# Top-32 attention by subtracting what was left over, in a gated cross-attention and mixture-of-experts kernel

## The chip, the cores and the metric

One core of a Trainium2 chip runs the whole kernel. The metric is device time in microseconds (us) from launch to end. Engines are named as in the profile: PE (TensorE), DVE (VectorE), ACT (ScalarE), POOL (GpSimd) and SP (SyncE, which here only starts DMAs).

## The reference, cut to what matters

There are 32 sequences of 128 text tokens with 128 features, and each has 77 context tokens. Cross-attention has 4 heads of 32 features. Only the 32 highest of the 77 scores of a row count:

```
scores = einsum('bthd,bghd->bhtg', Q, K) / sqrt(32)      # 32 x 4 x 128 x 77
topv, topi = top_k(scores, 32)
probs = softmax(topv)                  # over the 32 chosen alone
attn = zeros.at[..., topi].set(probs)  # the other 45 are zero
c_t = einsum('btg,bgd->btd', attn.mean(heads), x_vision @ Wv)
scale_in, shift_in = split(c_t @ W_film_in + b_film_in)   # and the same with _out
x = layernorm(x); x = x * (1 + mod * scale_in) + mod * shift_in
```

Behind that stand a long convolution over the tokens (a state-space layer, made into 128 Toeplitz matrices), a second modulation, a feed-forward block with GELU, and a layer that sends each token to two of eight experts. The change touches the attention alone.

## The kernel before, in words

**Stages.** About the first 48 us go to loads and to the convolution kernel, which DVE, POOL and ACT compute from the state-space parameters. Then comes the attention: 8 groups (`N = 8`) of 4 sequences (`GROUP = 4`). Behind it, from about 278 us, come the convolution, the feed-forward block and the experts.

**One group of the attention.** The 128 tokens lie on the partitions. ACT evicts the scores of one head of the 4 sequences from PSUM to `S` (`s_a`, one instruction of 128 x 308). DVE then picks the 32 highest of each row in four rounds (`topk_a`): in each round, for each of the 4 sequences, `max` finds the 8 highest of 77 and `match_replace` writes -3e38 (`PICKED`) over them in the copy `left`. The copies of even and odd heads are apart. After the first round DVE writes the negated row maximum to `neg_max`, and ACT makes `P = exp(S - max)` of all 77 values (`exp_a`, four instructions of 128 x 77). One head later, behind the first round of the next head, DVE keeps of `P` only what is marked as picked and sums it (`select_a`, four instructions with an accumulated sum). At the group's end DVE forms `share` = text weight / sum (`share_a`), and POOL multiplies `P` by it into `A` (`weights_a`). PE sums the heads of `A` while it transposes them (`attnT_a`), multiplies by `V` (`cT_a`) and by the modulation weights (`film_a`); ACT evicts each result (`attnTev_a`, `cTev_a`, `fo_a`), and POOL applies the inner modulation (`xin_a`).

**What runs beside it.** While DVE picks for group i, the other engines prepare group i + 1: DVE's statistics (`stats_a`) and mask row (`bias_a`), POOL's `rstd_a` and `affine_a`, ACT's `norm_a`, PE's transposes, projections and scores. They also finish group i - 1.

**Order.** Each engine's order is written out by hand in `dve_a`, `pool_a`, `act_a` and `pe_a`, and engines wait for each other by counting semaphores. Groups 0, 1 and 7 are written out; groups 2 to 6 are a hardware loop (`eng.Fori` in `steps_of`), and to it belong the small spacing instructions `apart` and `apart_pool`. After the last group PE's queue holds `rev_pe` (reversing the input in time), the transposed attention of group 7, and the convolution; `rev_pe(4)` and `rev_pe(5)` stand ahead of `attnT_a(N - 1)` and wait for DVE's `rev_low`, which stands behind `share_a(N - 1)` on DVE.

## Time and profile before

| | |
|---|---|
| median of 3 runs | 656.19 us (654.6 to 656.67) |
| the profiled execution | 653.95 us |
| its span, first to last instruction | 652.1 us |
| mean granted TensorE clock | 0.836 of full |
| busy: DVE / PE / POOL / ACT | 75% / 70% / 54% / 43% of the span |

Busy shares are of the whole span. A record's duration is from its start to the end of its writes; records of one engine can overlap, so the pitch from one start to the next, not the duration, is what an instruction costs in a dense row.

### The profile page before, as it was taken

Reading aid. Unit: us, or ns where it says so; the run is one execution under the profiler, and the core shown is the slowest. Engines: PE = TensorE matmul, PEld = TensorE weight load, DVE = VectorE, ACT = ScalarE, POOL = GpSimd, SP = SyncE. Lnnn points to the kernel's source line nnn. Section 1 sums busy time; section 2 is a strip of 40 time slices with the busy share of each in tenths; the row PEclk is TensorE's granted clock in tenths of the full one; section 3 lists DMA queues with packets and bytes.
Section 4 is the critical chain, followed back from the end, with each engine's and each line's share of the span. In section 5 each row is a group of like instructions: output and inputs, shape, how many; then the busy total and the mean of one; then the engine's idle time right before and its main releaser. Section 6 shows DMA issues by size and latency. Waiting matters only on the chain.

```text
span 652.1 us, 14465 instructions
## 1 busy us (share of the span) xinstructions
PE 457.6 (70%) x3710; PEld 339.8 (52%) x3710; DVE 486.5 (75%) x2923; ACT 277.7 (43%) x658; POOL 354.3 (54%) x438
## 2 busy tenths in 40 slices
PE   0426387968668486687755587798988987899930
PEld 0315374654526354346734465486767866777720
DVE  7948999999999999931247778776767777544448
ACT  5704343635335263421066455556353544344400
POOL 5999173564837453226334447657575775734420
PEclk9997567878777787976578897999999987999975
DMA  4000028438080000000160001212211222422146
GB/s 140 23 1 3 13 20 154 87 66 152 0 152 7 0 0 1 1 0 5 47 241 1 0 13 38 66 38 72 59 54 55 75 67 63 117 58 59 43 154 253
DMA packets 58741, 39.13 MB, mean 60 GB/s; under 512 B 40184, under 2 KB 52536, under 8 KB 58424
## 3 DMA queue, kind: packets, MB, share of 16 engines
q1 hardware_dynamic: 52912, 28.27, 17.8%
q0 software_dynamic: 4320, 8.92, 4.1%
q10 hardware_dynamic: 1448, 1.19, 0.7%
q8 instruction: 31, 0.51, 0.3%
q14 instruction: 30, 0.25, 0.1%
HBM read 26.22 MB, written 12.14 MB: 59 GB/s over the span
## 4 chain that ended last, share of the span: by engine, by line
DVE 37%; PE 31%; POOL 14%; issue 10%; ACT 4%; DMA 2%; DVEq 0%; POOLq 0%; SPq 0%; ACTq 0%
DVE top L388 9%; DVE left_odd L392 7%; DVE Y L392 6%; PE PS L1116 5%; PE PS L767 4%; PE PS L1104 3%; POOL rs L695 3%; POOL TOEP L1545 3%; DVE Y L408 3%; DVE X L1153 3%; PE PS L1099 3%; PE PS L1106 2%; POOL XS L914 2%; PE PS L1117 2%; PE PS L1105 2%
## 5 line engine op out<-in xcount | busy, mean ns | idle before, releaser
L1144 POOL DMA_INDIRECT YP<-TOEP x71 | 69.1, 974 | 64.2 <-DVE TOEP L1091 28.5
L1130 DVE SCALAR_TENSOR_TENSOR TOEP<-PS,TOEP 128x512 f16<-128x512 f32 x71 | 48.9, 689 | 61.5 <-ACT TOEP L1126 61.5
L445 PE MATMUL PS<-ident,Y 128*77 128x128 f32 x256 | 45.4, 359 | 47.1 <-POOL Y L434 47.1
L914 POOL DMA_INDIRECT XS<-XIN x64 | 62.9, 983 | 24.8 <-issue 19.5
L445 PEld LDWEIGHTS PS<-ident,Y 128*77 128x77 f32 x256 | 43.9, 210 | 49.3 <-issue 43.8
L1126 ACT ACTIVATE TOEP<-PS 128x512 f16<-128x512 f32 x71 | 42.3, 596 | 59.5 <-PE PS L1106 58.7
L1106 PE MATMUL PS<-TOEP 128*128 128x128 f16 x284 | 61.6, 231 | 0.0
L1104 PE MATMUL PS<-TOEP 128*128 128x128 f16 x284 | 61.1, 230 | 0.0
L1105 PE MATMUL PS<-TOEP 128*128 128x128 f16 x284 | 60.1, 226 | 0.0
L1116 PE MATMUL PS<-TOEP 128*128 x284 | 55.2, 275 | 6.3 <-DVE TOEP L1138 3.8
L695 POOL TENSOR_TENSOR rs<-mv,mhalf 128x4 f32<-128x4 f32 x24 | 34.1, 1422 | 38.4 <-DVE mv L687 34.5
L392 DVE MATCH_REPLACE8 Y<-top,Y 128x77 f32<-128x77 f32 x256 | 53.8, 218 | 0.0
L388 DVE MAX8 top<-Y 128x8 f32<-128x77 f32 x320 | 51.8, 220 | 0.0
L1117 PE MATMUL PS<-TOEP 128*128 x284 | 50.8, 219 | 0.0
L417 ACT ACTIVATE Y<-Y,neg_max 128x77 f32<-128x77 f32 x128 | 35.2, 348 | 29.1 <-DVE neg_max L395 29.0
L286 ACT ACTIVATE xl<-X,rs 128x128 f32 (+1 forms) x32 | 13.2, 481 | 76.5 <-POOL rs L272 45.0
L1085 ACT ACTIVATE TOEP<-PS 128x256 f16<-128x256 f16 x71 | 27.0, 381 | 40.9 <-PE PS L1077 39.4
L477 PE MATMUL PS<-WF,CT 128*128 128x512 f32 x64 | 44.2, 779 | 0.0
L392 DVE MATCH_REPLACE8 left_odd<-top,left_odd 128x77 f32<-128x77 f32 x192 | 40.3, 217 | 0.0
L767 PE MATMUL PS<-W,TOEP 128*128 128x128 f32 x256 | 37.1, 311 | 0.0
L1116 PEld LDWEIGHTS PS<-TOEP 128*128 128x128 f16 x284 | 27.7, 98 | 17.4 <-issue 9.1
L767 PEld LDWEIGHTS PS<-W,TOEP 128*128 128x128 f32 x256 | 35.2, 223 | 2.2 <-issue 2.2
(279 smaller groups left out, 1376.1 us busy)
## 6 DMA issues: line engine op xcount, KB each, us to landing
TOEP<-kpad SPq DMA_DIRECT2D x8, 1024.0 KB, 8.9
TOEP<-XS SPq DMA_DIRECT2D x71, 65.0 KB
TOEP<-in_E SPq DMA_DIRECT2D x2, 2048.0 KB, 10.9
FO<-YP SPq DMA_DIRECT2D x8, 512.0 KB, 6.7
X<-in_x SPq DMA_DIRECT2D x8, 256.0 KB, 6.5
out<-X SPq DMA_DIRECT2D x8, 256.0 KB, 3.0
YP<-TOEP POOLq DMA_INDIRECT x71, 2.3
XS<-XIN POOLq DMA_INDIRECT x64, 2.3
```

Source lines behind the costliest of these rows:

```text
L388: nc.vector.max(top[:, r, j, :], src).then_inc(st.max_done, 1)
L392: nc.vector.match_replace(l[:, j, :], top[:, r, j, :], src, PICKED).then_inc(repl_done, 1)
L445: last = nc.tensor.matmul(PS[0:G, 3, j * T:(j + 1) * T], A[:, h, j, :], ident[:, :], start=h == 0, stop=h == H - 1)
L695: nc.gpsimd.tensor_tensor(rst[:, 1, :], mvt[:, :, 1], mhalf[:, :], ALU.pow).then_inc(signal, 1)
L767: last = nc.tensor.matmul(o, hid[:, c, j * T:(j + 1) * T], W2[:, c, :], start=False, stop=c == CH - 1, skip_group_check=True)
L914: nc.gpsimd.indirect_dma_start(out=XS.ap(), out_offset=bass.IndirectOffsetOnAxis(ap=slots[:, s, n:n + 1], axis=0), in_=xrow[:, s, n % GROU ...
L1104: nc.tensor.matmul(o, w[0], x[0], start=False, stop=False, skip_group_check=True)
L1105: nc.tensor.matmul(o, w[0], x[1], start=False, stop=False, skip_group_check=True)
L1106: last = nc.tensor.matmul(o, w[1], x[0], start=False, stop=c == CH - 1, skip_group_check=True)
L1116: nc.tensor.matmul(o, h[0], E2s[:, bass.ds(e, 1), c, :], start=c == 0, stop=False, skip_group_check=True)
L1117: nc.tensor.matmul(o[:, D:], h[1], E2s[:, bass.ds(e, 1), c, 0:D], start=False, stop=c == CH - 1, skip_group_check=True)
L1144: nc.gpsimd.indirect_dma_start(out=YP.ap(), out_offset=bass.IndirectOffsetOnAxis(ap=dest[:, j:j + 1], axis=0), in_=ys[:, j % YS_RING, :], ...
```

## The change

- The pick on DVE stays, with the negated maximum now from `tensor_reduce` over the 8 of the first round instead of `tensor_scalar` over the first of them. All four rounds' maxima are kept (`top`).
- `select_a` goes. ACT makes two more sets of exponentials a head: `dropped_a` over `left` (picked places become exp(-3e38) = 0; four instructions of 128 x 77), and `chosen_a` over the 32 picked values (four of 128 x 32). POOL then subtracts, `P = P - exp(left)` (`drop_a`, one instruction of 128 x 308 a head), and DVE sums the chosen ones of all heads in one `tensor_reduce` (`share_a`, 128 x 16 from 128 x 512).
- `share_a`, the last `drop_a` and `weights_a` of a group move into the next group; `stats_a` moves behind head 0.
- The mask rows of groups 1 to 7 are made ahead of the attention (seven `tensor_scalar`, 97 x 308 to bf16), in the stretch in which DVE waits for POOL's last values of the convolution kernel.
- The loop is written out: all 8 groups are straight code, without `apart` and `apart_pool`.
- `left` has four copies; two use `W1g` and `W2`, so that `W1g` is computed, and `W2` loaded (now by SP), after the attention. Other scratch lies in `FO`.

```diff
-        def topk_a(eng, i, h):
...
-                    nc.vector.tensor_scalar(neg_max[:, h, :], top[:, 0, :, 0], -1.0, None,
-                                            ALU.mult).then_inc(st.neg_done, 1)
-                    if h:
-                        select_a(eng, i, h - 1)
+        def topk_a(eng, i, h, r):
...
+            if r == 0:
+                nc.vector.tensor_reduce(neg_max[:, h, :], best[:, 0, :, :], AX.X, ALU.max, negate=True).then_inc(st.neg_done, 1)
...
-        def select_a(eng, i, h):
-            wait(eng, st.exp_done, i, PER["exp"], (h + 1) * GROUP)
-            eng.wait_ge(repl_done_of[h % 2], ROUNDS * GROUP)
-            apart(eng, i)
-            for j in range(GROUP):
-                p = P[:, h, j, :]
-                nc.vector.scalar_tensor_tensor(out=p, in0=left[h % 2][:, j, :], scalar=PICKED, in1=p, op0=ALU.is_equal,
-                                               op1=ALU.mult, accum_out=total[:, h, j:j + 1]).then_inc(st.sel_done, 1)
...
+        def dropped_a(eng, i, h):
...
+                nc.scalar.activation(l[:, j, :], l[:, j, :], ACT.Exp,
+                                     bias=neg_max[:, h, j:j + 1]).then_inc(st.left_exp, 1)
+        def chosen_a(eng, i, h):
+            wait(eng, st.neg_done, i, H, h + 1)
+            wait(eng, st.picked, i, PER["exp"], (h + 1) * GROUP)
+            wait(eng, st.share_done, i, PER["share"], 1 - PER["share"])
+            for j in range(GROUP):
+                nc.scalar.activation(chosen[:, h, j, :].rearrange("p (r n) -> p r n", r=ROUNDS), top[:, h, :, j, :],
+                                     ACT.Exp, bias=neg_max[:, h, j:j + 1]).then_inc(st.top_exp, 1)
+        def drop_a(eng, i, h):
+            wait(eng, st.left_exp, i, PER["exp"], (h + 1) * GROUP)
+            wait(eng, st.exp_done, i, PER["exp"], (h + 1) * GROUP)
+            nc.gpsimd.tensor_tensor(P[:, h, :, :], P[:, h, :, :], left[h][:, :, :],
+                                    ALU.subtract).then_inc(st.dropped, 1)
...
         def share_a(eng, i):
-            wait(eng, st.sel_done, i, PER["exp"], H * GROUP)
+            wait(eng, st.top_exp, i, PER["exp"], H * GROUP)
+            nc.vector.tensor_reduce(total[:, :, :].rearrange("p h j -> p (h j)"),
+                                    chosen.rearrange("p h j n -> p (h j) n"), AX.X,
+                                    ALU.add).then_inc(st.share_done, 1)
...
         def dve_a(eng, i, has_prev, has_next):
+            topk_a(eng, i, 0, 0)
+            topk_a(eng, i, 0, 1)
+            if has_prev:
+                share_a(eng, i - 1)
+            topk_a(eng, i, 0, 2)
+            topk_a(eng, i, 0, 3)
             if has_next:
                 stats_a(eng, i + 1)
...
         def pool_a(eng, i, has_prev, has_next):
+            if has_prev:
+                drop_a(eng, i - 1, H - 1)
+                weights_a(eng, i - 1)
+            xb_a(eng, i)
             if has_next:
                 rstd_a(eng, i + 1)
+            v_a(eng, i)
+            drop_a(eng, i, 0)
+            drop_a(eng, i, 1)
+            if has_next:
                 affine_a(eng, i + 1)
...
             if has_prev:
                 xin_a(eng, i - 1)
...
+            drop_a(eng, i, 2)
 
         def act_a(eng, i, has_prev, has_next):
+            if has_prev:
+                chosen_a(eng, i - 1, H - 1)
+                dropped_a(eng, i - 1, H - 1)
+            chosen_a(eng, i, 0)
+            exp_a(eng, i, 0)
+            s_a(eng, i, 3)
+            exp_a(eng, i, 1)
             if has_next:
                 norm_a(eng, i + 1)
...
             link(nc.vector.tensor_tensor(kg["sa"], kg["sa"], kg["mag"], ALU.mult))
+            bias_a(dve, range(1, N))
             dve.wait_ge(st.kg_pool, KG_POOL)
...
             steps_of(act, act_a, (kernel_out,))
+            dropped_a(act, N - 1, H - 1)
+            chosen_a(act, N - 1, H - 1)
```

Behind `norm_a`, ACT's order in a group is now: `attnTev(i-1)`, `trev(i+1)`, `dropped(i,0)`, `cTev(i-1)`, `dropped(i,1)`, `qkvev(i+1)`, `vev(i+1)`, `chosen(i,1)`, `exp(i,2)`, `s(i+1,0)`, `dropped(i,2)`, `fo(i-1)` first half, `chosen(i,2)`, `fo(i-1)` second half, `exp(i,3)`, `s(i+1,1)`, `s(i+1,2)`.

## Rows read from the trace of the kernel before

**Rows 1.** The page: busy us and share by engine.

```profile
PE 457.6 (70%) x3710; PEld 339.8 (52%) x3710; DVE 486.5 (75%) x2923; ACT 277.7 (43%) x658; POOL 354.3 (54%) x438
```

**Rows 2.** Busy time by windows, one loop group and the last group: window, length, engines.

```profile
165.67:194.26 28.59, 19.70 (x104) 12.99 (x104) 27.69 (x248) 12.48 (x38) 16.49 (x23) 0.80 0.48 87
251.70:278.50 26.80, 17.12 (x68) 10.69 (x68) 26.51 (x231) 10.57 (x32) 7.41 (x6) 0.82 0.01 1
```

**Rows 3.** The chain that ended last, group 7, inside one head: start, us, what.

```profile
255.71 0.56 DVE top L388 x4
...
257.11 0.56 DVE top L388 x4
...
266.24 0.63 DVE Y L408 x8
```

**Rows 4.** Timeline of DVE between two groups: start, us, engine, line, operation.

```profile
136.80 0.25 DVE L424 RECIPROCAL share<-total 128x16 f32<-128x16 f32 x1
137.18 0.17 DVE L426 TENSOR_TENSOR share<-share,text_w 128x16 f32<-128x16 f32 x1
...
138.05 0.87 DVE L235 BATCH_NORM_STATS2 stats<-X 128x6 f32 x4
...
139.18 0.68 DVE L308 TENSOR_SCALAR bias_rows<-ctx_mask 97x308 bf16 x1
139.79 0.23 DVE L388 MAX8 top<-Y 128x8 f32<-128x77 f32 x1
```

**Rows 5.** Timeline of POOL at the same place.

```profile
137.43 2.25 POOL L434 TENSOR_TENSOR Y<-Y,share 128x1232 f32<-128x1232 f32 x1 [1.42 <-DVE share L426]
```

**Rows 6.** Line 395, the negated maximum: duration ns least/median/most, first and last start.

```profile
L395 DVE TENSOR_SCALAR neg_max<-top x32: 147/154/1031, 50.3 to 272.4; 128x4 f32<-128x4 f32 x32
```

**Rows 7.** DVE by lines, 49 to 279 us: busy us, mean ns, idle before.

```profile
L408 DVE SCALAR_TENSOR_TENSOR Y<-Y 128x77 f32<-128x77 f32 x64 | 11.8, 237 | 3.8 <-ACT Y L417 3.7 <-issue 0.2
...
L395 DVE TENSOR_SCALAR neg_max<-top 128x4 f32<-128x4 f32 x32 | 7.4, 232 | 0.0
```

**Rows 8.** Timeline of DVE in the experts stage: a reduction and the instruction behind it.

```profile
427.97 0.41 DVE L1138 TENSOR_REDUCE TOEP<-PS 128x128 f32<-128x256 f32 x1
428.30 0.14 DVE L1056 TENSOR_SCALAR V_next<-PS 1x8 int32<-1x8 f32 x1
```

**Rows 9.** Waits, 137 to 251 us: us in total, times, longest.

```profile
POOL idle_pool L226 <- ACT late_rows L484: 38.5, 4, 10.0
```

**Rows 10.** Timeline of ACT: four exponentials of 77 columns and what follows them.

```profile
173.37 1.09 ACT L417 ACTIVATE Y<-Y,neg_max 128x77 f32<-128x77 f32 x4
174.37 0.40 ACT L374 ACTIVATE Y<-PS 128x308 f32<-128x308 f32 x1
```

**Rows 11.** Timeline of POOL: one addition over 512 columns.

```profile
190.43 1.26 POOL L494 TENSOR_TENSOR XIN<-XIN,late_rows 128x512 f32 x1
```

**Rows 12.** Timeline of PE: transposing the attention, and two of the modulation's matmuls.

```profile
168.40 5.39 PE L445 MATMUL PS<-ident,Y 128*77 128x128 f32 x32 [6.65 <-POOL Y L434]
...
181.84 1.85 PE L477 MATMUL PS<-WF,CT 128*128 128x512 f32 x2
...
210.41 1.13 PE L477 MATMUL PS<-WF,CT 128*128 128x512 f32 x2
```

**Rows 13.** Timeline of DVE ahead of the attention.

```profile
19.53 3.43 DVE L1747 TENSOR_TENSOR TOEP<-TOEP 128x3072 f32<-128x3072 f32 x1
...
41.05 2.97 DVE L1778 TENSOR_TENSOR TOEP<-TOEP 128x1024 f32<-128x1024 f32 x1 [7.48 <-POOL TOEP L1548]
```

**Rows 14.** Timeline of POOL in the same stretch.

```profile
19.83 5.27 POOL L1548 TENSOR_SCALAR TOEP<-TOEP 128x128 f32<-128x128 f32 x2
```

**Rows 15.** The chain that ended last, at the end of group 7.

```profile
277.41 0.40 DVE Y L408 x4
...
279.45 3.75 PE PS L595 x4
283.20 4.19 PE PS L445 x32
```

More of the change, by code:

```diff
@@ L138, in build @@
         eps = sb("eps", [128, GROUP])
-        idle = sb("idle", [1, 1])
-        idle_pool = sb("idle_pool", [128, 4])
         taken = 0
@@ L164, in build @@
                 sb("left_odd", [128, GROUP, G])]
-        top = sb("top", [128, ROUNDS, GROUP, 8])
+        W1g = sb("W1g", [D, HID])
+        left += [w[:, 0:GG].rearrange("p (j g) -> p j g", j=GROUP)
+                 for w in (W1g[:, :], W2[:, :, :].rearrange("p c d -> p (c d)"))]
+        heads = FO[:, B - GROUP:B, :].rearrange("p j d -> p (j d)")
+        chosen = heads[:, 0:H * GROUP * K_TOP].rearrange("p (h j n) -> p h j n", h=H, j=GROUP)
+        top = heads[:, H * GROUP * K_TOP:2 * H * GROUP * K_TOP].rearrange("p (s r j n) -> p s r j n", s=H, r=ROUNDS, j=GROUP)
         neg_max = sb("neg_max", [128, H, GROUP])
@@ L202, in build @@
         S_ = {}
-        for name in """loads_first loads_kernel loads_skip kg_mag loads_mlp loads_moe x_loaded ctx_loaded bn_done consts kg_chain kg_pool kg_act
+        for name in """loads_first loads_kernel loads_skip kg_mag loads_mlp loads_w2 loads_moe x_loaded ctx_loaded bn_done consts kg_chain kg_pool kg_act
             kg_mm kern_out kern_skip kern_split kpad_written toep_loaded masks masks_clear v_moved rev rev_act rev_dve
             film_params gates_done rows_scaled xb stats_a rstd_a norm_a pool_a tr_a trev_a bias_ready qkv
-            qkvev scores S_ready max_done repl_done_even repl_done_odd neg_done exp_done sel_done share_done weights attnT
+            qkvev scores S_ready max_done repl_done picked neg_done exp_done left_exp top_exp dropped share_done weights attnT
             attnTev cT cTev film fo fi xin xin_last conv y_ready""".split():
@@ L210, in build @@
         st = type("Sems", (), S_)
-        repl_done_of = (st.repl_done_even, st.repl_done_odd)
         def sl(i):
             return bass.ds(i * GROUP, GROUP)
-        def apart(eng, i):
-            if not isinstance(i, int):
-                nc.vector.memset(idle[:, :], 0.0)
-        def apart_pool(i, k=0):
-            if not isinstance(i, int):
-                nc.gpsimd.tensor_tensor(idle_pool[:, k:k + 1], mhalf[:, 0:1], mhalf[:, 0:1], ALU.add)
         PER = dict(stats=GROUP, rstd=8, norm=GROUP, pool=7, tr=1, trev=1, bias=1, qkv=3, qkvev=3, scores=H,
-                   S=H, neg=H, exp=H * GROUP, share=2, weights=1, attnT=1, attnTev=1, cT=1, cTev=1, film=GROUP, fo=GROUP, xin=2, fi=GROUP)
+                   S=H, neg=H, exp=H * GROUP, share=3, weights=1, attnT=1, attnTev=1, cT=1, cTev=1, film=GROUP, fo=GROUP, xin=2, fi=GROUP)
         def mean_var(eng, src, mvt, signal):
@@ L303, in affine_a, with bias_a @@
                                     ALU.add).then_inc(st.pool_a, 1)
-        def bias_a(eng, i):
-            wait(eng, st.scores, i, H, 0)
-            nc.vector.tensor_scalar(bias_rows[0:97, :], ctx_mask[0:97, bass.ds(i * GG, GG)], -MASKED, MASKED,
-                                    ALU.mult, ALU.add).then_inc(st.bias_ready, 1)
+        bias_of = [FO[:, i * GROUP, :].bitcast(BF16)[:, 0:GG] for i in range(N - 1)] + [bias_rows[:, :]]
+        def bias_a(eng, groups):
+            for i in groups:
+                nc.vector.tensor_scalar(bias_of[i][0:97, :], ctx_mask[0:97, i * GG:(i + 1) * GG], -MASKED, MASKED,
+                                        ALU.mult, ALU.add).then_inc(st.bias_ready, 1)
         def tr_a(eng, i):
@@ L431, in weights_a @@
         def weights_a(eng, i):
-            wait(eng, st.share_done, i, 2, 2)
+            wait(eng, st.share_done, i, PER["share"], PER["share"])
+            wait(eng, st.dropped, i, H, H)
             wait(eng, st.attnT, i, 1, 0)
@@ L472, in film_a @@
             wait(eng, st.cTev, i, 1, 1)
-            last = min(i + 2, N - 1) if isinstance(i, int) else i + 2
+            last = min(i + 2, N - 1)
             wait(eng, st.qkvev, last, 3, 3)
@@ L568, in pe_a, with steps_of @@
             if has_next:
+                scores_a(eng, i + 1, 1)
                 scores_a(eng, i + 1, 2)
                 scores_a(eng, i + 1, 3)
-        def steps_of(eng, body, between=(), first=2, last=1):
-            for i in range(first):
-                body(eng, i, i > 0, True)
+        def steps_of(eng, body, between=()):
+            for i in range(N):
+                body(eng, i, i > 0, i < N - 1)
                 if i < len(between):
                     between[i]()
-            with eng.Fori(first, N - last) as i:
-                body(eng, i, True, True)
-            for i in range(N - last, N):
-                body(eng, i, True, i < N - 1)
         def rev_bank(g):
@@ L1478, in _ @@
                 load(i)
+            sp.wait_ge(st.dropped, N * H)
+            sp.dma_start(W2[:, :, :], t["W2"]).then_inc(st.loads_w2, 16)
             sp.wait_ge(st2.stage_clear, 2)
@@ L1606, in _ @@
             steps_of(pool, pool_a, (kernel_parts,))
+            drop_a(pool, N - 1, H - 1)
+            weights_a(pool, N - 1)
             moe_constants(pool)
@@ L1783, in _ @@
             steps_of(dve, dve_a)
+            share_a(dve, N - 1)
             dve.wait_ge(st2.prep_pe, 1)
```

101 lines of the change are left out of this document (54 added, 47 removed).

## The prediction

> **What bounds the kernel now.** I read the page's busy line first: DVE leads, with PE close behind [rows 1], but a share of the whole span says nothing about one stage. The windows do. In one group of the attention's loop DVE is busy for 27.69 of 28.59 us, PE for 19.7, POOL for 16.5 and ACT for 12.5 [rows 2]. So the attention, from 48.9 us (the first maximum at 50.3 [rows 6] less one round) to 277.41 [rows 15], is 228.5 us of DVE working nearly without a pause, and whatever leaves DVE's queue there shortens the kernel as long as the others keep up. The chain of waits shows the price of what stays: a round of 8 picks for 4 sequences takes 1.40 us, start to start [rows 3]. Four selects take 0.63 us on the same chain. A record is longer than the pitch (0.41 against 0.33 us for a reduction [rows 8]), so pitches are summed here and durations are not. A group's own length, by the terms below, falls from 28.6 to 4 x (4 x 1.40 + 0.10) + 1.2 + 1.13 = 25.1 us.
>
> **What DVE does afterwards, from first pick to last.**
> - Rounds: 8 groups x 4 heads x 4 rounds x 1.40 = 179.2 us, as before.
> - Negated maxima: 32. `tensor_scalar` costs a pitch of about 0.07 us when nothing disturbs it. A reduction over 32 elements does not occur. One over 256 has a pitch of 0.33 [rows 8], which is the upper end; 0.07 is the lower. I take 0.10, since nearly all of 0.33 should go with the count. That is 3.2 us (2.2 to 10.6).
> - `share_a`, seven of them inside the stretch. The sum over 512 elements is twice rows 8: 0.6, and 0.72 with the wait for its end (0.41 to 1.0). Reciprocal to multiply is 0.38 now, register work included [rows 4]; I take 0.35. The multiply blocks the next pick for 0.12. Together 1.2 us, so 8.4 us.
> - Statistics, seven of them: 138.05 to 139.18 is 1.13 us [rows 4], so 7.9 us.
> - Sum: 198.7 us where 228.5 stand, 29.8 less.
>
> **The same from what goes away.** Selects inside the stretch: 31 x 0.63 = 19.5. DVE's waits for ACT's exponentials ahead of a select: 3.8 [rows 7]. Negations behind POOL: 32 with a mean of 232 ns against a median of 154 make 2.5 [rows 6, 7]. Mask rows: 7 x 0.61 = 4.3 [rows 4]. Loop end, from the seam's 2.99 us less its work of 2.24: 0.75 x 5 = 3.8 [rows 4]. That is 33.9, against 7 x 0.7 for the new sum, 1.0 for reductions in place of negations, and 1.1 for the one set of statistics that used to stand ahead of the stretch. It leaves 26.9. The two ways differ by 2.9 us, which no single row names (the spacing instructions are in it). I take 29.3, near the direct sum, and keep 26.9 for the range.
>
> **Why some instructions were slow.** The mask row of a loop group starts at 139.18 and ends at 139.86, 0.18 us after POOL's multiply, which ends at 139.68 [rows 4, 5]; a negation took 1031 ns where the median is 154 [rows 6]. Both are `tensor_scalar`. The other way round, POOL's two `tensor_scalar` took 5.27 us under DVE's 3.43 us product of two tensors [rows 13, 14]. The Trainium skill, "SBUF — State Buffer", section "Who interferes with whom", states that DVE and GpSimd share a port pair under an exclusive lock, that `tensor_scalar` may take it, and that `tensor_reduce` on trn2 never does. The trace agrees for the first two, and no reduction in it lies under a long POOL instruction. By that rule all 2.5 us of negation stalls go; without it they could stay. A page also speaks against the edit: "VectorE: DVE Perf Modes", section "Rules for kernel authors", says of `tensor_reduce` on a hot path that it is the slowest DVE operation and that one should consider restructuring. By it the sum would be nearer the upper end of 10.6 us for the negations, 7.4 us more.
>
> **The start.** Seven mask rows, at some 0.2 us each when free, make 1.4 us on DVE, and DVE waits 7.48 us there [rows 13]. The cover is good, but POOL's chain ends that wait, and a mask row can hold POOL up as in rows 14: up to 1.4 us on the path. One set of statistics and one mask row leave the path ahead of the first pick, 1.3 us. Net 0. Without the cover it would be +1.4.
>
> **ACT, POOL and PE.** Four exponentials of 77 columns have a pitch of 1.00 us [rows 10]; four of 32 columns are taken at the same (0.8 to 1.0). So ACT gains 4 x (1.0 + 1.0) = 8 us a group: 20.5 of 25.1. It now blocks in order: `chosen(i,0)` stands ahead of all the exponentials and waits for the last round of head 0, 6.9 us into the group (four rounds, 0.1, 1.2). From there it has 18.5 us of work up to `chosen(i,3)`, so that one ends 1.3 us into the next group at best (25.1 + 0.3, and its own 1.0). `share_a` asks for it after two rounds, 2.9 us in. The slack is 1.5 us, and every wait of ACT on PE in between eats it. PE's transposes took 5.39 us in one group and 4.19 at the end [rows 12, 15]; one sequence's modulation took 1.85 us in one group and 1.13 in another [rows 12], 2.9 us over four. I therefore expect a stall in some groups: 0.3 us on average, over six groups 1.8 us.
> POOL gains 4 `drop_a` of 308 columns: from 0.56 (a quarter of 2.25 [rows 5]) to 1.0, below 1.26 for 512 [rows 11]; at 0.75 it is 3.0 us, so 19 of 25 with the spacing gone. Its longest wait, 9.6 us a group for ACT's evictions [rows 9], absorbs them. The order is the risk: `xin(i-1)`, `drop(i,2)`, `drop(i,3)` stand ahead of `weights(i)`, and late evictions delay all three.
>
> **The end.** Now four selects, reciprocal and multiply stand between the last pick and the share: 0.63 + 0.29 + 0.17 = 1.1 us. Then come `rev_low(0)`, `rev_pe(4)`, `rev_pe(5)` and the transposes, 4.6 us from the share to 283.20 [rows 15], and these stay. Afterwards ACT makes `dropped(7,3)` and `chosen(7,3)` in that order, 2.1 us, then DVE 0.72 + 0.29 + 0.17: 3.3. All of the added 2.1 us is on the path, since `rev_low` stands behind `share_a` on DVE. POOL's last `drop_a` ends inside it. `W1g` and the 256 KB of `W2` are not needed until the feed-forward block, with the whole convolution in between, which hides them; without that cover the load would cost its landing time, a few us. They cost 0.
>
> **Sum.** -29.3 + 1.8 + 2.1 + 0 = -25.4 us. Against the profiled execution's 653.95 us that is 628.5; that execution lies 2.2 us below the median of 656.19, so I forecast 630.8 for the median. Everything behind 278 us is the same code and only starts earlier.
>
> **Rivals.**
> - *The ring through ACT, PE and POOL sets the pace* (chance 0.2). With PE slow in most groups, ACT waits about 3 us longer than in my count and `share_a` 1.6 to 3 us longer a group. For: ACT's slack of only 1.5 us; the granted clock of 0.80 in a loop group [rows 2]. Against: ACT blocks until 6.9 us into the group anyway, so a delay of one group is not handed on. With 1.6 us x 6 it is 640; with 3 it is 649.
> - *Slower than before* (0.04). The place is `weights(i)`: late evictions of `fo(i-1)` push `xin`, two `drop_a` and `weights`, which makes `attnT(i)` and the next `fo` later still, and the delay is handed on. It decides once a group takes over 28.3 us, 3.2 us over my 25.1; at 30 us it adds 1.7 x 8 = 14, so 670.
> - *All of the gain and no stalls* (0.08): the direct sum, the lock gone, reductions at 0.07: 627.
> - *Written-out code is fed too slowly* (0.04). Against: the last group is straight code too, and with statistics (1.1) and a mask row (0.6) added its 26.8 us would be 28.5, the loop's pace [rows 2]. At 1 us a group, 638.
> - *My forecast* (0.64): 625 to 636 of its own.
>
> **Range and chances.** 623 to 643 holds the forecast, the free case, slow feeding and the near half of the ring's; the ring's far end and a loss are outside. About 2 us of 656 (0.3%) is what runs can tell from no change. Faster 0.93, same 0.02, slower 0.05.
>
> **What would show it.** Right: a group pitch of 25 to 25.5 us; no negation above 0.25 us; one 512-element reduction a group of about 0.6; `share_a` waiting for ACT by well under 1 us; from the last pick to the share 3.3 us. Wrong: DVE idle ahead of the sum for over 1.5 us a group with ACT named as releaser; POOL's `weights` later than 5 us into a group; first pick after 50.5 us; or a change of the convolution and experts by over 2 us.

## The result, and the profile of the changed kernel

The changed kernel takes 628.96 us (median of 4 runs, 626.04 to 629.27) where the kernel before takes 656.1 (4 runs, 654.6 to 656.67): 0.958 of it, with a 95% interval of 0.9547 to 0.9612. I had said 630.8, with 623 to 643. The profiled execution takes 629.27 us, 24.7 less than the 653.95 of before; my sum said 25.4. (Medians leave out an execution in a slower state, over 1.5% above the fastest of its kernel; there was one, 637.56 us in the repeat of the changed kernel further down.)

The page's busy line of the changed kernel, which answers to [rows 1]:

```profile
span 627.5 us, 14171 instructions
...
PE 446.3 (71%) x3710; PEld 335.5 (53%) x3710; DVE 462.8 (74%) x2630; ACT 334.4 (53%) x914; POOL 378.1 (60%) x455
```

DVE has 24 us less to do, ACT 57 more and POOL 24 more. The windows of two stretches of 25 us (window, length, then PE, weight load, DVE, ACT and POOL, and the granted clock) answer to [rows 2]:

```profile
75.00:100.00 25.00, 17.75 (x101) 12.63 (x102) 23.27 (x193) 19.91 (x72) 18.89 (x25) 0.79 0.50 80
175.00:200.00 25.00, 18.56 (x106) 12.97 (x104) 24.93 (x211) 20.02 (x73) 19.49 (x25) 0.86 0.19 37
```

In the second one DVE is busy for 24.93 of 25.00 us. It still sets the pace. In the first it is 1.73 us short of full. The waits of DVE from first pick to the last share (engine, what waited, releaser: sum, times, longest) say what for:

```profile
DVE total L426 <- ACT FO L414: 4.1, 3, 2.1
```

It is the sum of the chosen exponentials, which waits for ACT at three places: 1.66 us at 76.90, 0.41 at 227.17, and 2.08 at 250.18, behind the last pick. The other five sums wait for nothing.

DVE's timeline at a seam between two groups (start, us, engine, line, operation) answers to [rows 4, 8]:

```profile
100.51 0.18 DVE L387 TENSOR_REDUCE neg_max<-FO 128x4 f32<-128x32 f32 x1
100.61 0.65 DVE L378 MAX8 FO<-Y 128x8 f32<-128x77 f32 x4
...
102.00 0.68 DVE L426 TENSOR_REDUCE total<-FO 128x16 f32<-128x512 f32 x1
102.70 0.25 DVE L431 RECIPROCAL share<-total 128x16 f32<-128x16 f32 x1
102.99 0.41 DVE L433 TENSOR_TENSOR share<-share,text_w 128x16 f32<-128x16 f32 x1
103.33 0.65 DVE L378 MAX8 FO<-Y 128x8 f32<-128x77 f32 x4
...
106.11 0.86 DVE L226 BATCH_NORM_STATS2 stats<-X 128x6 f32<-128x128 f32 x4
106.89 0.36 DVE L229 BATCH_NORM_AGGREGATE mv<-stats 128x2 f32<-128x6 f32 x4
107.18 0.66 DVE L378 MAX8 FO<-Y 128x8 f32<-128x77 f32 x4
```

From start to start a negated maximum costs 0.10 us, the whole share 1.33 here (102.00 to 103.33), the statistics 1.07. The share's multiply is 0.41 us here and 0.17 at 228.18, where the next pick follows after 0.09; there the share costs 1.10 (227.17 to 228.27). Over the seven shares inside the stretch the cost is 1.09 to 1.54 us, 1.23 on average.

Put side by side, the two profiled executions give this account (us; "before" from [rows 6, 15] and the same view):

| | before | after | difference |
|---|---|---|---|
| first pick | 48.89 | 48.61 | -0.3 |
| first pick to last | 228.42 | 199.49 | -28.9 |
| last pick to the end of the share | 1.33 | 3.26 | +1.9 |
| share to the start of the convolution | 21.86 | 21.30 | -0.6 |
| convolution to the end | 351.64 | 354.86 | +3.2 |
| span | 652.14 | 627.52 | -24.6 |

The last difference does not come from the moved `W1g` and `W2`: the first matmul that reads `W1g` starts 32.3 to 32.4 us behind the start of the convolution before and after. It builds up in the experts stage, whose code did not change. Its windows, two of before and the same two of after, counted from each one's convolution:

```profile
460.00:500.00 40.00, 36.41 (x372) 29.78 (x370) 28.16 (x132) 18.08 (x39) 23.71 (x28) 1.00 0.21 59
...
550.00:600.00 50.00, 45.69 (x482) 36.13 (x482) 26.46 (x84) 19.41 (x41) 25.05 (x27) 0.96 0.27 75
```

```profile
432.20:472.20 40.00, 36.59 (x371) 30.47 (x370) 27.79 (x124) 18.05 (x38) 24.00 (x26) 0.96 0.22 61
...
522.20:572.20 50.00, 44.44 (x452) 34.97 (x453) 25.74 (x83) 19.39 (x42) 24.68 (x26) 0.90 0.26 72
```

PE has the granted clock (third number from the end) at 1.00 and 0.96 before, at 0.96 and 0.90 after, and got 30 matmuls less done in the last window. Over all the profiled executions of this study this part takes from 351.6 to 354.9 us, so 3 us between two single profiles do not show what an edit did. The three profiles of kernels with the old attention stand at the low end, though (351.6 to 352.6), and the eleven with the new one at 352.5 to 354.9; whether the change costs a us or two there is left open.

### The profile page after: what moved, and what is told of

The parts are those of the page before. It is cut to its first block, busy times and chain, and to the rows that moved or that the text cites. A ratio compares the mean times of both kernels' runs of the same rounds, so it can differ in the third digit from the quotient of the medians.

```text
span 627.5 us, 14171 instructions
## 1 busy us (share of the span) xinstructions
PE 446.3 (71%) x3710; PEld 335.5 (53%) x3710; DVE 462.8 (74%) x2630; ACT 334.4 (53%) x914; POOL 378.1 (60%) x455
## 4 chain that ended last, share of the span: by engine, by line
PE 38%; DVE 34%; POOL 12%; issue 7%; ACT 7%; DMA 2%; POOLq 0%; DVEq 0%; ACTq 0%; SPq 0%
DVE FO L378 9%; PE PS L1140 6%; PE PS L791 4%; PE PS L1128 3%; POOL rs L719 3%; DVE left_odd L384 3%; PE PS L1123 3%; DVE W L384 3%; DVE W1g L384 3%; DVE Y L384 3%; PE PS L1130 3%; POOL TOEP L1571 3%; DVE X L1177 3%; PE PS L1129 2%; POOL XS L938 2%
## 5 line engine op out<-in xcount | busy, mean ns | idle before, releaser
L938 POOL DMA_INDIRECT XS<-XIN x64 | 63.3, 988 | 25.1 <-issue 19.5
L1140 PE MATMUL PS<-TOEP 128*128 x284 | 58.2, 285 | 6.5 <-DVE TOEP L1162 4.5
L1141 PE MATMUL PS<-TOEP 128*128 x284 | 53.6, 226 | 0.0
L414 ACT ACTIVATE FO<-FO,neg_max 128x32 f32<-128x32 f32 x128 | 30.5, 319 | 26.7 <-DVE Y L384 26.7
L485 PE MATMUL PS<-WF,CT 128*128 128x512 f32 x64 | 37.4, 667 | 0.0
L769 PE MATMUL PS<-xlT,W1g 128*128 128x512 f32 x64 | 35.4, 680 | 2.4 <-ACT TOEP L776 1.5
L378 DVE MAX8 FO<-Y 128x8 f32<-128x77 f32 x224 | 36.5, 225 | 0.0
L1123 PE MATMUL PS<-AT,CT 128*128 128x512 f16 x71 | 29.8, 419 | 5.9 <-issue 4.4
## 6 DMA issues: line engine op xcount, KB each, us to landing
TOEP<-in_E SPq DMA_DIRECT2D x2, 2048.0 KB, 10.4
```

Source lines behind the costliest of these rows:

```text
L378: nc.vector.max(best[:, r, j, :], src).then_inc(st.max_done, 1)
L938: nc.gpsimd.indirect_dma_start(out=XS.ap(), out_offset=bass.IndirectOffsetOnAxis(ap=slots[:, s, n:n + 1], axis=0), in_=xrow[:, s, n % GROU ...
L1140: nc.tensor.matmul(o, h[0], E2s[:, bass.ds(e, 1), c, :], start=c == 0, stop=False, skip_group_check=True)
L1141: nc.tensor.matmul(o[:, D:], h[1], E2s[:, bass.ds(e, 1), c, 0:D], start=False, stop=c == CH - 1, skip_group_check=True)
```

## The experiments

For each I read the same three things: the stretch from first pick to last, DVE's waits inside it, and the difference, which is DVE's own work. Runs of one call share the runs of before (656.94 us in the first call, 656.01 in the second, 656.44 in the last); ratios are to these. Only the last call also holds the changed kernel, so in the first two a distance to it goes by the ratios, 0.958 (0.9547 to 0.9612) being that of the changed kernel.

**Parts of the change laid on the kernel before.** The first edit is the loop written out, alone:

```diff
-        def steps_of(eng, body, between=(), first=2, last=1):
...
+            for i in range(N):
+                body(eng, i, i > 0, i < N - 1)
```

> The kernel before with its loop over groups 2 to 6 written out, and so without the spacing instructions; nothing else of the change. My account: the loop end costs 0.75 us of DVE five times and the spacing up to 2.9 us in all, so 4 to 6.5 us faster than before (650 to 652). Rival, written-out code is fed too slowly: no faster than before, and DVE idle between groups with no releaser named.

653.45 us, 0.996 (0.9939 to 0.9981), where I had said 4 to 6.5 us less. The stretch is 226.41 us, 2.0 less than before. The idle gaps at the loop's ends are gone (0.53 to 0.58 us each) and the spacing too, but the mask row now reaches DVE sooner and lies longer under POOL's product with the share, and ends only 0.16 us after it:

```profile
165.88 1.50 DVE L308 TENSOR_SCALAR bias_rows<-ctx_mask 97x308 bf16<-97x308 uint8 x1
```

```profile
164.97 2.25 POOL L434 TENSOR_TENSOR Y<-Y,share 128x1232 f32<-128x1232 f32 x1 [1.51 <-DVE share L426]
```

Six mask rows inside the stretch take 8.6 us (1.15 to 1.51 each) where before they take 4.8. Those 3.8 us are about what is missing from the forecast. From the reciprocal to the next pick a seam takes 2.88 or 2.89 us, against 2.99 at four seams of before.

The second adds the reductions and the mask rows made ahead:

```diff
-                    nc.vector.tensor_scalar(neg_max[:, h, :], top[:, 0, :, 0], -1.0, None,
-                                            ALU.mult).then_inc(st.neg_done, 1)
+                    nc.vector.tensor_reduce(neg_max[:, h, :], top[:, 0, :, :], AX.X, ALU.max,
+                                            negate=True).then_inc(st.neg_done, 1)
...
-                bias_a(eng, i + 1)
...
-            bias_a(dve, 0)
+            bias_a(dve, range(1))
...
+            bias_a(dve, range(1, N))
```

> The kernel before, written out, with the two small edits as well: negated maxima by tensor_reduce and the mask rows of groups 1 to 7 made ahead of the attention. Selects, order of the engines and everything else stay. My account: beyond the written-out kernel 7 x 0.61 for mask rows and 2.5 of negation stalls go, 1.0 for the reductions and about 1 for POOL held up by the mask rows come: 4 to 5.5 us faster than the written-out kernel (645 to 647). The rest to the changed kernel (629) is then the subtraction with its new order, 16 to 18 us. Rival, the small edits carry most of the gain: under 640.

647.93 us, 0.986 (0.9813 to 0.9907), 5.5 less than the first edit alone. The stretch is 224.02. Without its waits DVE's work is 218.1 where the first edit alone has 222.5, so 4.4 us are gone from its queue; but its waits rise from 3.9 to 5.9, since two selects now wait longer for the exponentials:

```profile
DVE Y L410 <- ACT Y L419: 5.9, 2, 3.9
```

ACT's timeline at the longer one shows why (the exponentials of head 0 stand behind the normalisation of the next group):

```profile
56.66 1.65 ACT L286 ACTIVATE xl<-X,rs 128x128 f32<-128x128 f32 x4 [22.29 <-POOL rs L271]
58.33 1.28 ACT L419 ACT_TABLE_LOAD   x1
59.62 1.11 ACT L419 ACTIVATE Y<-Y,neg_max 128x77 f32<-128x77 f32 x4
```

And a second thing took the place of what was saved. DVE's timeline and POOL's at one spot:

```profile
107.75 1.29 DVE L410 SCALAR_TENSOR_TENSOR Y<-left_odd,Y 128x77 f32<-128x77 f32 x1
```

```profile
107.65 1.30 POOL L496 TENSOR_TENSOR XIN<-XIN,late_rows 128x512 f32<-128x512 f32 x1 [11.46 <-ACT late_rows L486]
```

A select takes 0.24 us, and 1.28 to 1.31 where it starts under POOL's addition of 1.30. Before, 127 of the 128 selects are at 0.31 us or less; here five stand at 1.28 to 1.31, and all 128 sum to 35.4 us instead of 30.3. Shortening DVE's queue moved the selects under POOL's additions: 5.1 us of what the edits saved.

What follows from both: the three edits together bring DVE's work from 224.8 to 218.1 us (before, the waits of 3.65 taken off 228.42). The other 20.7, to 197.4, come with the new order: 19.5 for the selects less 4.9 for the new sum, by the prediction's own terms, are 14.6, and the 5.1 of stalled selects go with the selects. That leaves 1.0 without a name. No run splits the new order further, so this last account is a sum of terms, not an experiment.

**The negated maximum again by `tensor_scalar`, in the changed kernel.**

```diff
-                nc.vector.tensor_reduce(neg_max[:, h, :], best[:, 0, :, :], AX.X, ALU.max, negate=True).then_inc(st.neg_done, 1)
+                nc.vector.tensor_scalar(neg_max[:, h, :], best[:, 0, :, 0], -1.0, None, ALU.mult).then_inc(st.neg_done, 1)
```

> The changed kernel with the negated maxima by tensor_scalar again, everything else as changed. If tensor_scalar and POOL's instructions lock each other out, some of the 32 negations land under a POOL instruction, more often than before since POOL is now busy for 19 of 25 us a group: several rows of 0.3 to 1.2 us, and 2 to 8 us slower than the changed kernel. If there is no such lock: 32 x 0.03 = 1 us faster, all rows near 150 ns.

634.49 us, 0.9684 (0.9647 to 0.972), slower than the changed kernel by the ratios, as expected. DVE's rows by line, first the changed kernel and then this one (busy us, mean ns):

```profile
L387 DVE TENSOR_REDUCE neg_max<-FO 128x4 f32<-128x32 f32 x32 | 5.6, 176 | 0.0
```

```profile
L387 DVE TENSOR_SCALAR neg_max<-FO 128x4 f32<-128x4 f32 x32 | 12.6, 393 | 0.0
```

The least of the 32 is 0.152 us and the longest 1.21; with the reduction the longest is 0.18. The longest one stands under an instruction of POOL and ends 0.03 us after it:

```profile
190.69 1.21 DVE L387 TENSOR_SCALAR neg_max<-FO 128x4 f32<-128x4 f32 x1
```

```profile
190.61 1.26 POOL L344 TENSOR_TENSOR V<-V_next,ones 77x512 f32<-77x512 f32 x1 [3.13 <-PE PS L467]
```

The reductions of the changed kernel lie under the same additions and take 0.17 to 0.18 us. DVE's work is 204.1 us (205.07 less 1.01 of waits) where the changed kernel has 197.4: 6.7 more, and the records' sum is 7.0 more. So the stall on this small instruction is worth over twice the 2.5 us that the old kernel showed [rows 6, 7]. POOL now works more, which fits, but no run separates that from where the two queues happen to meet. The Trainium skill, "SBUF — State Buffer", section "Who interferes with whom", says that `tensor_scalar` can take the port pair that DVE shares with GpSimd and that `tensor_reduce` on trn2 never contends for it; the rows above agree with it.

**The mask rows back in the loop.**

```diff
+                bias_a(eng, range(i + 1, i + 2))
...
-            bias_a(dve, range(1, N))
```

> The changed kernel with each group's mask row made behind the statistics of the group before again, into its own row as changed. My account: 7 x 0.25 to 0.6 us come back to DVE's queue, POOL stands idle at that place (it waits for the statistics), and about 1 us at the start comes back because POOL is not held up there: 0.5 to 3 us slower. Rival, the mask rows cost nothing anywhere: same within 0.3 us of first pick to last.

632.73 us, 0.9651 (0.9604 to 0.9699). The stretch is 203.20 with 2.9 of waits, so DVE's work is 3 us more; the first pick comes 1.0 us sooner. Net 2 us, inside the spread of this kernel's own profiles: too small to be told apart by this run, though both parts have the sign that was expected.

**The tail.** The last two sets of exponentials of ACT in the other order, so that the sum can start after the first:

```diff
-            dropped_a(act, N - 1, H - 1)
             chosen_a(act, N - 1, H - 1)
+            dropped_a(act, N - 1, H - 1)
```

> The changed kernel with the two last steps of ACT in the attention swapped: the 32 chosen values of head 3 of group 7 before the values left over. The sum on DVE then waits for one set of exponentials and not two: 1.0 us earlier, and so is everything behind it, 628 where the changed kernel is 629; last pick to share 2.3 us instead of 3.3. If PE and not the share sets the end of the attention: the share 1.0 us earlier and the convolution's start unchanged.

633.46 us, 0.9656 (0.9628 to 0.9684), where I had said 628. By the ratios it is slower than the changed kernel, and the swap of two steps at the end doesn't explain that; the changed kernel was not run in this call, so what the swap is worth stays open. In the profile ACT came to the tail late:

```profile
253.20 0.38 ACT L492 ACTIVATE late_rows<-PS 128x256 f32<-128x256 f32 x1 [0.66 <-PE PS L485]
...
253.74 1.10 ACT L397 ACTIVATE Y<-Y,neg_max 128x77 f32<-128x77 f32 x4
254.74 0.95 ACT L414 ACTIVATE FO<-FO,neg_max 128x32 f32<-128x32 f32 x4
```

DVE waited 3.80 us for line 414. What was late is the modulation on PE (line 485), which took 8.37 us here. The next edit adds `rev_high(0)` ahead of the last `chosen_a` and `rev_low(0)` ahead of the last `share_a`, and moves `kernel_out` in group 1 behind `chosen_a(0, 3)`:

```diff
                 chosen_a(eng, i - 1, H - 1)
+                if i == 1:
+                    late_out[0]()
                 dropped_a(eng, i - 1, H - 1)
...
+            rev_high(act, 0)
             chosen_a(act, N - 1, H - 1)
+            dropped_a(act, N - 1, H - 1)
...
+            rev_low(dve, 0)
             share_a(dve, N - 1)
```

> The changed kernel with three moves of order and no other work: the swap at the end; the first high part of the reversed input (ACT) and the first low part (DVE) ahead of the last chosen values and the last share, in the gap in which DVE waits 2.1 us; and the eviction of the convolution kernel (ACT, 2.6 us) behind the chosen values of group 0, so that the first share does not wait 1.7 us. My account: 1.0 + about 1.4 at the end + 1.7 at the start, 3 to 4.5 us faster than the changed kernel. Rival, the transposes of the attention wait for POOL's product in any case: only 1.0 + 1.7.

631.41 us, 0.9636 (0.9595 to 0.9676), where I had said 3 to 4.5 us faster than the changed kernel: that gain doesn't show either. In the profile, which is the fastest of its four executions (626.19), the tail is 2.25 us instead of 3.26, with `rev_low(0)` already inside it, and the stretch 198.65. All eight modulations took 5.25 us in this execution, and only one sum in the stretch waits. It is the second one, though, not the first:

```profile
101.30 0.69 DVE L426 TENSOR_REDUCE total<-FO 128x16 f32<-128x512 f32 x1 [1.78 <-ACT FO L414]
```

**ACT's order the other way:** `dropped_a(i-1, 3)` ahead of `chosen_a(i-1, 3)` in each group.

```diff
-                chosen_a(eng, i - 1, H - 1)
                 dropped_a(eng, i - 1, H - 1)
+                chosen_a(eng, i - 1, H - 1)
```

> The changed kernel with ACT's first two steps of a group swapped, the left-over values ahead of the chosen ones, so that the chosen values are 1.0 us later for DVE's share, with the same work. If ACT's slack before the share is the 0.3 to 1.2 us that the trace shows: DVE waits 0 to 0.7 us ahead of the sum in most groups, 1.5 to 4 us slower in all. If the slack were over 1 us everywhere: same. If the delay is handed on from group to group (the ring sets the pace): over 6 us slower.

633.24 us, 0.9641 (0.9602 to 0.968). I had expected waits of 0 to 0.7 us; five sums wait (2.63, 2.21, 2.96, 2.00, 0.60 us), 10.4 in all, and the sum of the tail 4.13; DVE's work stays at 196.8. The waits don't grow from group to group. Against a repeat of the changed kernel (below) that is 3.7 us more, of which the order explains at most the 1.1 us of one set of exponentials in each group that waits.

**POOL's subtraction twice,** once into a spare tile:

```diff
+            wait(eng, st.spared, i, H, h)
+            nc.gpsimd.tensor_tensor(spare_p[:, :, :], P[:, h, :, :], left[h][:, :, :], ALU.subtract).then_inc(st.spared, 1)
+            wait(eng, st.spared, i, H, h + 1)
             nc.gpsimd.tensor_tensor(P[:, h, :, :], P[:, h, :, :], left[h][:, :, :],
                                     ALU.subtract).then_inc(st.dropped, 1)
```

> The changed kernel with each of POOL's 32 subtractions made twice, once into a spare tile that nobody reads. POOL gains 3.4 us a group: 23 of 24.8. My account: POOL's product with the share comes 1 to 2.5 us later, PE and ACT behind it, and ACT's slack ahead of the share is gone: DVE stalls of 0.5 to 2.5 us a group, 4 to 15 us slower. If POOL's idle time absorbs it all: same as the changed kernel, and POOL's doubled work then was never near the bound.

640.65 us, 0.9779 (0.9738 to 0.9819). DVE's waits from first pick on, the share's row:

```profile
DVE total L430 <- ACT FO L415: 15.4, 8, 3.6
```

All eight sums wait. POOL's row of the addition that waits for ACT's evictions shows how much room it had, first in the changed kernel, then here:

```profile
L501 POOL TENSOR_TENSOR XIN<-XIN,late_rows 128x512 f32<-128x512 f32 x7 | 8.9, 1270 | 14.6 <-ACT late_rows L492 14.6
```

```profile
L505 POOL TENSOR_TENSOR XIN<-XIN,late_rows 128x512 f32<-128x512 f32 x7 | 8.9, 1269 | 3.6 <-ACT late_rows L496 3.6
```

14.6 us over 7 groups are 2.1 us a group, and the edit adds 4 x 0.84 = 3.4. That took up POOL's room and lengthened the ring. The road is: `weights` late (7.6 to 10.1 us into the next group, 4.1 to 7.0 in the changed kernel), so the transposes and the modulation (it starts 21.0 to 23.1 us into the group in all seven, 16.0 to 20.5 in the changed kernel), and behind them ACT's evictions and the chosen exponentials.

**The changed kernel again, two versions with more slack, and PE kept busy,** all in one call with 5 rounds (before: 656.44). First without an edit:

> The changed kernel itself once more, as the yardstick of this comparison. In the profiles so far the granted clock of TensorE fell at other moments in each execution; where it was at its lower level during the modulation matmuls of a group (6.9 to 8.5 us instead of 5.25), DVE waited 0.4 to 2.0 us ahead of the next sum. If that is the cause of the spread, this profile again has waits after just those groups, first pick to last between 199.5 and 204 us, and a median of 629 to 633.

629.93 us (median of 5), 0.9576 (0.9544 to 0.9607). DVE's work is 197.0 us as in the first profile (197.4), but the waits are 6.7 instead of 2.1. PE's timeline shows where the longest comes from:

```profile
192.83 1.12 PE L485 MATMUL PS<-WF,CT 128*128 128x512 f32 x2
...
194.21 2.03 PE L485 MATMUL PS<-WF,CT 128*128 128x512 f32 x2
...
199.24 2.04 PE L485 MATMUL PS<-WF,CT 128*128 128x512 f32 x2
```

A pair takes 1.12 us, and 2.03 to 2.07 once the granted clock is at its lower level, 1.2 of 2.4 GHz; it is 1.00 of full from 188.00 to 194.00 us, and then, third number from the end:

```profile
194.50:200.50 6.00, 6.00 (x8) 1.36 (x7) 6.00 (x53) 3.31 (x13) 2.50 (x2) 0.50 0.00 1
```

So one group's modulation is 5.25 us or up to 8.45. ACT evicts each half behind it, and the share waits:

```profile
201.32 0.39 ACT L492 ACTIVATE late_rows<-PS 128x256 f32<-128x256 f32 x1 [1.79 <-PE PS L485]
...
203.47 0.95 ACT L414 ACTIVATE FO<-FO,neg_max 128x32 f32<-128x32 f32 x4
```

```profile
204.46 0.69 DVE L426 TENSOR_REDUCE total<-FO 128x16 f32<-128x512 f32 x1 [2.01 <-ACT FO L414]
```

Two more groups of this execution with a modulation of 6.85 us (142.7 and 221.2) have waits of 1.16 and 1.91 behind them. A group with 5.25 us has none, save the first share, which has another cause. The length of the modulation is not all: the one at 221.2 also started late, 21.4 us into its group instead of 17.8. The group itself was 2.1 us longer by the wait of 2.01, and the other 1.5 are its transposes, slow as well (6.63 us against 5.15 in the first profile, where a modulation of 6.85 us cost 0.41).

The two with more slack: the edits of the tail above, with `exp_a(i, 3)` ahead of the second half of `fo(i-1)`; and this, with `share_a` one round later:

```diff
+            exp_a(eng, i, 3)
...
-            exp_a(eng, i, 3)
```

> The kernel with the three moves (tail, first low part, kernel eviction), and one more: the exponentials of head 3 ahead of the second half of the modulation's evictions on ACT, so that 1.0 us of ACT's work falls into its wait for PE. By my account a slow modulation then costs DVE 1.0 us less: no waits after a 6.9 us one, about 1 us after an 8.5 us one; first pick to last 197.5 to 200, and 4 to 6 us faster than the changed kernel. Rival, the sums wait for ACT's work and not for PE: the waits stay as they are, and only the moves' 2.5 to 4 us show.

```diff
             if has_prev:
                 share_a(eng, i - 1)
-            topk_a(eng, i, 0, 2)
...
+            topk_a(eng, i, 0, 2)
+            if has_prev:
+                share_a(eng, i - 1)
```

> As the kernel with more slack, with each share formed after the third round of head 0 instead of the second: DVE asks for ACT's result 1.4 us later, and POOL's product, PE's transposes and the rest of the group before come 1.4 us later as well. If slack ahead of the share is all that matters: no waits at all, same or up to 1 us faster than with more slack. If the later transposes push ACT's chain by the same 1.4 us: no gain, and the waits come back at the next group, same or slower by 1 to 3 us.

(In the second fence `topk_a(i, 0, 2)` moves ahead of the share.) They take 627.09 us, 0.9543 (0.9516 to 0.9571), and 624.66 us, 0.95 (0.9476 to 0.9524). For the first I had said 4 to 6 us faster than the changed kernel; it is 2.8, and the intervals overlap. The second beats both kernels: its interval lies below that of the changed kernel in the same call, 5.3 us for all its moves of order together. From the first it isn't quite told apart, so the one round by itself is not priced. Its waits inside the stretch are 1.49 and 0.86 us, and a modulation of 6.85 us (at 193.4) costs it 0.86. The first still had one wait of 4.61 us, at 104.40, behind a slow modulation whose group had its `weights` 7.8 us in.

Last, 24 matmuls of no use ahead of the transposes, in groups 1 to 6, to see whether a busy PE keeps its clock:

```diff
+            wait(eng, st.fo, i, GROUP, 0)
+            if 0 < i < N - 1:
+                for k in range(FILL):
+                    nc.tensor.matmul(PS[:, 3, 0:128], ident[:, :], anti[:, :], start=True, stop=True)
             wait(eng, st.weights, i, 1, 1)
-            wait(eng, st.fo, i, GROUP, 0)
```

> The changed kernel with 24 extra 128-column matmuls on PE ahead of each group's transposes (groups 1 to 6), in PE's 5 to 6 us of waiting for POOL's product; their result is overwritten and used by nobody. If PE's waiting is what brings the clock to its lower level, the granted clock of the attention rises from 0.80 to 0.87 and above, the transposes take 4.2 us instead of 5.1 to 6.7, the modulation 5.25 everywhere, and the waits ahead of sums go: 1 to 4 us faster. If the clock falls all the same, or the fillers run into the transposes: same or slower.

628.35 us, 0.9569 (0.9533 to 0.9605), against 0.9576: no difference that can be told. The mean granted clock from 50 to 245 us rose to 0.88, from 0.77 in the unedited kernel of this call and 0.81 in its first profile, and the 32 transposes behind the filler took 3.66 to 3.72 us instead of 5.1 to 6.7:

```profile
179.96 3.66 PE L457 MATMUL PS<-ident,Y 128*77 128x128 f32 x32
...
191.63 2.08 PE L489 MATMUL PS<-WF,CT 128*128 128x512 f32 x2
```

But 12 us later, in the modulation, the pair took 2.08 us, and four modulations of this execution were slow. The clock was bought where it is little needed: with transposes of 3.72 us the product with `V` starts 12.66 us into its group, with 5.15 us in the changed kernel 12.63. Only behind a wait do they count: after one of 1.96 us, with transposes of 3.66, a modulation of 6.85 us cost 0.41 here, and 1.91 in the unedited kernel. The modulation has no such slack. The six executions fall apart, three at 625.2 to 626.2 us and three at 630.5 to 631.4, with mean granted clocks of 0.88 to 0.89 and 0.85; the profile is one of the first three, and what the others did in the modulation isn't known.

## Why the prediction was right, and where it missed

**DVE bounds the attention: right, and nearly all the rest follows.** The direct sum said 198.7 us of work from first pick to last; measured, without waits, are 197.4. The same figure is 196.8 to 197.6 in every version that keeps the work of DVE and POOL, whatever the waits (and 198.5 with POOL's subtraction doubled). The terms: negated maxima 0.10 us as taken; a round 1.39 to 1.40; the reduction of 512 elements 0.70; share 1.09 to 1.54, 1.23 on average (1.2 taken); statistics 1.07 (1.13). A group without waits is 24.80 us, not 25.1. Of my two ways to the sum, that from the terms that stay was 1.3 us off, and that from the terms that go 4.1 (26.9 saved against 31.0 measured, the new waits left out as in the sum): summing what will be there is the safer way when the edits reach into each other.

**What goes away: two terms mis-sized.** I gave the loop's end 3.8 us, with spacing up to 2.9 more in the gap between the two ways; the loop written out brought 2.0 of the stretch and 0.4% of the time, since the mask rows under POOL's product took back 3.8. The kernel before could have told me: at its first two seams, which are written out, the next pick comes 2.89 and 2.82 us behind the reciprocal, hardly sooner than the 2.99 of a loop seam. And in the old order a part of what left DVE's queue came back, 2.0 us as longer waits for exponentials and 5.1 as stalled selects. I had counted none of the three; they go away with the mask rows and the selects, so that the sum for the whole change was not hurt.

**The lock on small instructions: right, too small.** I took 2.5 us; the experiments give 6.7 for the negations under the new order, with more POOL work to meet, 3.8 for the mask rows when the loop alone is written out, and 5.1 for the selects when loop, negations and mask rows are changed and the selects stay. What is stalled depends on where two queues happen to meet; only an instruction that never stalls takes the risk away. What the Trainium skill says of `tensor_reduce` in "VectorE: DVE Perf Modes", section "Rules for kernel authors", that it is the slowest operation of DVE, didn't matter at 32 elements: 0.10 us. One reading of mine was wrong: I wrote that no reduction of the kernel before lies under a long POOL instruction. One does, in the experts stage: 0.42 us at 443.63, under a POOL record of 1.01 us that starts at 443.36, and it is no longer than the others.

**Stalls: the sum right by luck, the cause only half.** I forecast 1.8 us, 0.3 in each of six groups, from a slow PE. Measured are 2.07: 1.66 at the first share and 0.41 at one other. The first is not PE. ACT was evicting the convolution kernel:

```profile
73.36 2.41 ACT L1686 ACTIVATE TOEP<-PS 8x512 f32<-8x512 f32 x4
75.79 0.23 ACT L1688 ACTIVATE dskip_up<-dskip 128x32 f32<-128x32 f32 x1
75.93 0.94 ACT L414 ACTIVATE FO<-FO,neg_max 128x32 f32<-128x32 f32 x4
```

`kernel_out` stood in the code and I left it out of ACT's queue. Moving it behind `chosen` took the first wait away and gained nothing: the next group's sum then waited 1.78 us (1.49 with the share a round later), though no modulation was slow in that execution. POOL's timeline there shows the other road:

```profile
75.75 0.27 POOL L1630 TENSOR_TENSOR TOEP<-TOEP,dskip_up 128x32 f32<-128x32 f32 x1 [4.64 <-ACT dskip_up L1692]
...
78.86 2.25 POOL L442 TENSOR_TENSOR Y<-Y,share 128x1232 f32<-128x1232 f32 x1
```

POOL's steps on the convolution kernel (`kernel_parts`) stand ahead of the last `drop_a` and `weights_a` of group 0 and wait for this same eviction. The share was ready at 75.80, but `weights` started at 78.86, 30.8 us behind the first pick, and 30.7 in the changed kernel. No run moved POOL's steps back as well. The other kind of stall is not 0.3 everywhere but nothing in most groups and 0.4 to 2.0 behind a slow modulation; a repeat of the same kernel had 6.7 us of waits, 5.1 of them of this kind, so the 2.07 near my 1.8 is one draw out of a wide spread. The slack of 1.5 us that I worked out was about right, 1.2 where the group before had no wait and the modulation started 17.8 us in: one longer by 1.6 us costs 0.4 there, one longer by 3.2 costs 2.0. In three groups whose modulation started later by more than DVE itself was delayed (0.8, 1.5 and 1.6 us), 1.6 us more cost 1.2, 1.9 and 2.0.

**The rival of the ring: real in some groups, not the pace.** Its argument against, that a delay of one group is not handed on, holds when PE is fast in the next group: in the first profile the group after the wait takes 25.03 us, and 24.80 is what a group without waits takes. It fails when the transposes behind a wait are slow and the modulation after them too: in the repeat a wait of 2.01 us is followed by one of 1.91, where the same modulation alone cost 0.41. Its place was found (modulation, ACT's evictions, the share), and doubling POOL's subtraction makes it the pace: 8 waits, 15.4 us.

**ACT and POOL.** Four chosen exponentials have a pitch of 0.85 us (0.8 to 1.0; 1.0 taken), the subtraction a record of 0.84 and a pitch of 0.80 (0.75 taken). POOL had 2.1 us a group in hand. `weights` starts 4.1 to 4.6 us into five of the seven groups, but 7.0 into group 1 and 5.4 into group 7, past the 5 that I had named as a sign of being wrong; both stand behind a wait of the sum.

**Written-out code: not slow.** The rival had 1 us a group; a straight group without waits takes 24.80 us, which is what its terms add up to.

**The start: net right, one part not.** The first pick comes 0.3 us sooner (0 taken). The mask rows cost 0.39 us each, not 0.2:

```profile
33.84 2.42 DVE L300 TENSOR_SCALAR FO<-ctx_mask 97x308 bf16<-97x308 uint8 x6
36.18 0.31 DVE L300 TENSOR_SCALAR bias_rows<-ctx_mask 97x308 bf16<-97x308 uint8 x1
...
41.36 1.23 DVE L1809 TENSOR_TENSOR TOEP<-TOEP 128x1024 f32<-128x1024 f32 x1 [4.87 <-POOL TOEP L1574]
```

DVE still waits 4.87 us behind them, so the cover held; POOL's chain ended 1.0 us later, inside the bound of 1.4.

**The end: right.** +1.9 us for +2.1. The chain of waits, which answers to [rows 15]:

```profile
248.46 0.84 ACT W L406 x3
249.30 0.85 ACT FO L414 x4
...
250.18 0.70 DVE total L426
...
252.18 3.18 PE PS L620 x4
255.36 3.95 PE PS L453 x32
```

**The rest of the program: missed.** "The same code and only starts earlier" was 3.2 us off in the profiled execution, more than the 2 us that I had named as a sign of being wrong, and what lies ahead of the convolution came out 2.5 us better than my net (27.9 us less against 25.4). The two nearly cancel, so that the total came within 1 us is luck in part. The clocks above go with it, but no run isolated a cause; the other ten profiles of versions of the changed kernel have 352.5 to 354.5 there, so a good part of it is spread.

## What to carry to other kernels

Sum what the bounding engine will have to do, pitch by pitch, and keep its waits as a term of its own: the first is good to 1%, the second was 2 us in one execution of this kernel and 7 in another. When work moves to engines that feed the bounding one in order, write out their whole queue up to the instruction it waits for, one-off work in single groups too. Then put the consumer as late, and its producer as early, as the data allow: four moves of order that save no instruction were worth 5.3 us here.

## What the runs showed of the hardware that I had not expected

- A reduction of 128 x 32 floats costs a pitch of 0.10 us and one of 128 x 512 0.70; a `tensor_scalar` of 128 x 4 costs 0.07 to 1.1 us, by what POOL does.
- The granted clock fell to its lower level in the middle of a group's modulation, while PE was at work (1.00 of full to 194.00 us, 0.50 from 194.50 to 200.50), and fell in the modulation as well in a group with 5.6 us of filler matmuls and 3.66 us of transposes ahead of it.
- One and the same kernel, profiled twice, had 2.1 and 6.7 us of waits in the stretch, with the same 197 us of work.
- A select of 77 columns on DVE, 0.24 us by itself, takes 1.28 to 1.31 when it starts within 0.12 us of the start of a POOL addition of 1.30: the whole length of the other engine's instruction. Under POOL's `tensor_scalar` records of 0.6 us the selects stayed at 0.22 to 0.31.
- A mask row of 97 x 308 on DVE took 0.44 to 0.73 us in five of six groups of the kernel before, and 1.48 to 1.51 in five of six where it came sooner under POOL's product of 2.25.
